# Causal attention over eight heads: rows in quads, turns joined by two sets of semaphores

## The chip, the cores and the metric

One core of a Trainium2 chip. The metric is the device time of one launch in microseconds (us). The kernel before took 4033.01 us, the median of 3 runs (4016.08 to 4039.81).

## The reference, cut to what matters

A dynamic 3x3 filter over an image makes 4096 tokens of 64 features for each of 2 images; 77 text tokens are added, then comes a linear attention with cosine and sine features, and then the block that the change is about: causal attention with 4 heads of 16 features, 4 queries (experts, `ne`) for each key head, and a small network behind it.

```python
sx = einsum('bsh,ndh->bnsd', x, hl_w) + hl_b
q = einsum('bnsd,neod->bneso', sx, wq)
k = einsum('bnsd,nod->bnso', sx, wk)
v = einsum('bnsd,nod->bnso', sx, wv)
scores = einsum('bnesd,bntd->bnest', q, k) * d ** 0.5 + causal
att = softmax(scores, axis=-1)
qkv = einsum('bnest,bntd->bnesd', att, v)
```

s and t run over 4173 tokens, padded to 33 tiles of 128; b and n together make 8 heads of keys and values.

## The kernel before, in words

Four stages stand ahead of or behind the attention and are not touched: the filter, the linear attention, the projections (which write keys and queries as pairs of fp16 terms to scratch in DRAM), and the network at the end. Each stage is a block in which every engine has its own list of instructions, joined by semaphores.

The attention goes head by head; one head is a *turn* of a hardware loop (`Fori(0, TURNS)`, 8 turns). A *row* i is a tile of 128 queries with its 4 experts (512 columns); it needs the key tiles j = 0 to i, so a head has 33 x 34 / 2 = 561 blocks (i, j).

- Scores: one matmul of keys' tile j (51 partitions, 0 to 50) by row i's queries into one of 4 PSUM banks (`ps_ring`), L1209; a diagonal block has two matmuls more for the mask.
- Exponentials: ScalarE reads the bank and writes `prob`, a ring of 12, L1070.
- Products: matmuls of `vhead` (32 columns: 16 values, a one for the denominator, zeros) by `prob`, L1222. Four blocks make a group, each in a quarter (32 partitions) of the array. The four quarters hold four partial sums of the same row.
- Finish of a row: ScalarE copies the bank of sums to `osum` (L1082), TensorE transposes it into another bank (the *fold*, L1229), VectorE adds the four quarters (`fsum`, L1133) and takes the reciprocal of the denominator (L1137), GpSimd multiplies (L1035).
- Maxima: the exponent needs each row's maximum first. TensorE computes the scores again, in partitions 64 to 111, as items of up to 1024 columns in two buffers of two banks (`ps_max`, L1188), VectorE reduces each (L1119) and then the row (`nmax`, L1126), GpSimd splits the result into three bf16 terms (L1025 to L1031), TensorE transposes them (L1201) and ScalarE writes them as the *bias* into three rows of the query tile (L1074), so that the score matmul subtracts the maximum itself.

The maxima of rows 0 to 7 of a head are made in the turn before (`EARLY`), with keys from `ahead`; for the first head in an *opening* ahead of the loop. The order of all this on every engine is written out by a planner in Python, `Plan`, which keeps an account of when each engine is free and appends the next step; every engine then walks the same list of steps (`follow`). Rows go in ascending order. Queries lie in 3 slots of 4 rows and `qlast`, and SP loads a slot when its last scores are done.

At the end of a turn every engine waits for its own counters to be full and adds to `head_done`; SP waits for all four, clears the 18 semaphores of the loop (`clear`) and adds to `heads_clear`, for which all wait.

```python
sp.wait_ge(head_done, done)
sp.sem_inc(turns, 1)
sp.sem_clear(range(loop_sems[0].num, loop_sems[-1].num + 1))
sp.sem_inc(heads_clear, 1)
```

## Time and profile before

| what | us |
|---|---|
| median of 3 runs | 4033.01 |
| the profiled execution | 4038.61 |
| its span, first to last instruction | 4036.8 |
| TensorE matmuls busy | 3561.7 |
| VectorE busy | 3218.7 |
| ScalarE busy | 2794.1 |
| GpSimd busy | 371.7 |
| granted TensorE clock, mean | 0.922 of full |

Busy times are the union of an engine's recorded instructions. Idle time before a group of instructions is put down to what ended it. A window of the trace is given as start and end in us from the span's start; the turns of the loop begin near 427.8, 846.1, 1269.0, 1692.3, 2112.3, 2535.2, 2955.2 and 3375.1, and the last one ends near 3797.

### The profile page before, as it was taken

Reading aid. Unit: us, or ns where it says so; the run is one execution under the profiler, and the core shown is the slowest. Engines: PE = TensorE matmul, PEld = TensorE weight load, DVE = VectorE, ACT = ScalarE, POOL = GpSimd, SP = SyncE. Lnnn points to the kernel's source line nnn. Section 1 sums busy time; section 2 is a strip of 40 time slices with the busy share of each in tenths; the row PEclk is TensorE's granted clock in tenths of the full one; section 3 lists DMA queues with packets and bytes.
Section 4 is the critical chain, followed back from the end, with each engine's and each line's share of the span. In section 5 each row is a group of like instructions: output and inputs, shape, how many; then the busy total and the mean of one; then the engine's idle time right before and its main releaser. Section 6 shows DMA issues by size and latency. Waiting matters only on the chain. (4 is left out here: it accounts for less than half of the span.)

```text
span 4036.8 us, 66837 instructions
## 1 busy us (share of the span) xinstructions
PE 3561.7 (88%) x23868; PEld 1225.1 (30%) x23871; DVE 3218.7 (80%) x3714; ACT 2794.1 (69%) x5290; POOL 371.7 (9%) x1426
## 2 busy tenths in 40 slices
PE   5586999999999999999999999999999999999813
PEld 1363322233223322332223222322232223322303
DVE  7455789867887789778977898789878987788796
ACT  3413677777777777777877788778777777777611
POOL 5000100010001000100011000100010001000000
PEclk8758899989999999999999999999999999999956
DMA  1104000000000000000000000000000000000001
GB/s 61 24 1 134 23 9 5 5 23 9 9 5 23 9 9 5 19 13 5 9 16 13 9 5 12 20 9 5 6 23 12 6 5 23 9 9 5 13 0 21
DMA packets 54335, 62.61 MB, mean 16 GB/s; under 512 B 21203, under 2 KB 48979, under 8 KB 52163
## 3 DMA queue, kind: packets, MB, share of 16 engines
q1 hardware_dynamic: 53987, 58.10, 5.0%
q8 instruction: 203, 3.33, 0.4%
q14 instruction: 145, 1.19, 0.1%
HBM read 41.67 MB, written 16.40 MB: 14 GB/s over the span
## 5 line engine op out<-in xcount | busy, mean ns | idle before, releaser
L1119 DVE TENSOR_REDUCE pmax<-ps_max 128x1 f32<-128x1024 f32 (+4 forms) x2398 | 2675.7, 1157 | 370.4 <-PE ps_max L1188 321.6
L1070 ACT ACTIVATE prob<-ps_ring 128x512 f32<-128x512 f32 x4488 | 2305.0, 611 | 499.4 <-PE ps_ring L1209 426.1
L1209 PE MATMUL ps_ring<-query,keys 51*128 51x512 f16 x4224 | 1385.6, 387 | 141.9 <-issue 35.0
L1222 PE MATMUL ps_ring<-prob,vhead 128*32 128x512 f32 x8976 | 1263.3, 632 | 0.1
L1188 PE MATMUL ps_max<-keys,query 48*128 48x512 f16 (+3 forms) x4800 | 1168.5, 346 | 6.1
L1209 PEld LDWEIGHTS ps_ring<-query,keys 51*128 51x128 f16 x4224 | 336.7, 94 | 1351.8 <-ACT prob L1070 1068.2
L1188 PEld LDWEIGHTS ps_max<-keys,query 48*128 48x128 f16 x4800 | 323.7, 94 | 215.4 <-DVE pmax L1119 147.0
L1222 PEld LDWEIGHTS ps_ring<-prob,vhead 128*32 128x32 f32 x8976 | 233.9, 111 | 351.2 <-ACT prob L1070 186.8
L1133 DVE TENSOR_REDUCE fsum<-ps_ring 128x68 f32<-128x272 f32 (+3 forms) x264 | 111.7, 423 | 227.3 <-PE ps_ring L1229 227.3
L1082 ACT ACTIVATE osum<-ps_ring 128x512 f32<-128x512 f32 (+3 forms) x264 | 157.4, 596 | 143.8 <-PE ps_ring L1222 142.7
L1074 ACT ACTIVATE query<-ps_ring 3x512 f16<-3x512 f32 x264 | 155.0, 587 | 123.8 <-PE ps_ring L1201 119.8
L1035 POOL TENSOR_TENSOR attn<-fsum,rden 128x64 f32 x264 | 77.2, 292 | 1727.2 <-DVE rden L1137 1727.2
L1025 POOL CAST mpart<-nmax 128x4 bf16<-128x4 f32 x272 | 54.5, 200 | 1300.6 <-DVE nmax L1126 1300.6
L1229 PE MATMUL ps_ring<-con,osum 128*128 128x128 f32 (+3 forms) x1056 | 167.8, 281 | 6.4 <-ACT osum L1082 6.4
L1229 PEld LDWEIGHTS ps_ring<-con,osum 128*128 128x128 f32 (+3 forms) x1056 | 108.5, 140 | 183.5 <-issue 125.3
L1188 PE MATMUL ps_max<-ahead,query 48*128 48x128 f16 (+3 forms) x648 | 110.7, 287 | 24.3 <-DMA query<-queries_scratch 20.6
L1201 PE MATMUL ps_ring<-identb,mpart 128*32 128x128 bf16 x1088 | 113.4, 230 | 7.9 <-POOL mpart L1031 5.5
L1201 PEld LDWEIGHTS ps_ring<-identb,mpart 128*32 128x32 bf16 x1088 | 71.3, 99 | 130.6 <-ACT prob L1070 85.6
L1209 PE MATMUL ps_ring<-qlast,keys 51*128 51x512 f16 x264 | 89.7, 384 | 8.9 <-ACT prob L1070 4.3
L1403 PE MATMUL ps<-con,mix 128*128 128x128 f32 x33 | 7.4, 388 | 88.7 <-DVE mix L1331 88.4
L1211 PE MATMUL ps_ring<-mask_r,mask_a 64*128 64x256 bf16 x264 | 75.4, 286 | 0.0
L1188 PE MATMUL ps_max<-keys,qlast 48*128 48x512 f16 (+1 forms) x288 | 74.8, 362 | 0.3
(200 smaller groups left out, 1935.2 us busy)
## 6 DMA issues: line engine op xcount, KB each, us to landing
query<-queries_scratch SPq DMA_DIRECT2D x402, 64.0 KB, 2.5
queries_scratch<-part SPq DMA_DIRECT2D x4, 2112.0 KB, 6.6
keys<-keys_scratch SPq DMA_DIRECT2D x36, 128.0 KB
keys<-keys_scratch SPq DMA_DIRECT2D x36, 64.0 KB
keys_scratch<-part SPq DMA_DIRECT2D x1, 2112.0 KB, 6.7
con<-packed_dram SPq DMA_DIRECT2D x1, 2068.0 KB, 9.7
x_sb<-x_dram SPq DMA_DIRECT2D x2, 1024.0 KB, 8.5
tokens_scratch<-acc SPq DMA_DIRECT2D x8, 256.0 KB, 2.0
```

Of the source, the lines that this page charges most:

```text
L1035: nc.gpsimd.tensor_tensor(attn[:, i, bass.ds(h, 1), :].rearrange("p a (e f) -> p (a e) f", e=NE), fsum[:, i % 2, :, 0:HD], rden[:, i % 2, ...
L1070: nc.scalar.activation(prob[:, n % NP, :], ps_ring[plan.bank_of[step]][:, :], ACT.Exp, scale=float(HD) ** 0.5 / PRODUCT).then_inc(exp_done, 1)
L1074: nc.scalar.activation(queries_of(i)[BIAS:BIAS + 3], ps_ring[plan.bank_of[step]][BIAS:BIAS + 3, :].rearrange("p (e s) -> p e s", e=NE), AC ...
L1082: nc.scalar.activation(osum[0:k, i % 2, :], ps_ring[plan.bank_of[("sums", i)]][0:k, :], ACT.Copy)\
L1119: nc.vector.tensor_reduce(dst, src, AX.X, ALU.max).then_inc(max_read, 1)
L1133: nc.vector.tensor_reduce(fsum[:, i % 2, :, :], o[:, :, 0:HD + 1, 0:min(4, i + 1)], AX.X, ALU.add)\
L1188: last = nc.tensor.matmul(ps_max[n % 2][:, col0:col0 + w], queries_of(i)[UP:UP + TERMS3, e], source[UP:UP + TERMS3, key0:key0 + w], start= ...
L1201: last = nc.tensor.matmul(bank[BIAS:BIAS + 32, e * P:(e + 1) * P], mpart[:, n % 2, e * 32:(e + 1) * 32], identb[:, :], start=True, stop=True)
L1209: last = nc.tensor.matmul(o, keys[0:KM, j * P:(j + 1) * P], queries_of(i)[0:KM], start=True, stop=(j < i))
L1211: nc.tensor.matmul(o[:, :, 0:64], mask_a[0:UP, :], mask_r[0:UP, :, :], start=False, stop=False)
L1222: last = nc.tensor.matmul(bank[32 * q:32 * q + 32, :], vhead[:, jj, :], prob[:, nblock[(ii, jj)] % NP, :], start=(jj < 4), stop=(jj + 4 > ii))
L1229: last = nc.tensor.transpose(bank[:, e * P:e * P + k], osum[0:k, i % 2, e * P:(e + 1) * P], const("ident", 0, k, 0, k))
```

## The change

- Rows are taken in *quads*: row 0 alone, then 1 to 4, 5 to 8 and so on to 29 to 32, odd quads in ascending order, even ones in descending order (`row_order`). Each row of a quad has a quarter of the array for itself. A group of products takes one block from each quarter; when a quarter's row is done, it goes on with a row of the next quad (`groups`), so each pair of quads fills all four quarters to the end.
- The finish is made once for a quad: 9 copies, folds and reciprocals for a head instead of 33. There is nothing to add up; VectorE multiplies right out of the folded bank into `attn`, with one instruction for an ascending quad and four for a descending one. GpSimd's product is gone.
- The maxima made ahead are those of the first 16 rows in that order (0 to 12, 16, 15, 14) instead of 8.
- Two sets of semaphores (`signals`), used by turns in alternation. SP clears the set of the turn before while the present one runs. The last two groups of products of a head and its last finish are done in the next turn (`CARRY`, `PREVIOUS`). The turns are written out as: first turn, a loop of 3 rounds of two turns, and a closing turn that makes no maxima for a next head.
- Queries lie in 5 slots and `qfirst`; the pieces of keys are 24, 8 and 1 tiles.
- The planner's rules and constants differ: products are put in when both VectorE and ScalarE have over 1000 ns of work queued by its account.
- The maxima keep their two buffers of 1024 columns; their matmuls and reductions are the same.

```diff
-        QSLOTS = 3
-        QGROUPS = -(-TILES // 4)
-        EARLY_KEYS = 8 * P
+        QSLOTS = 5
+        QUADS = 1 + (TILES - 1) // 4
+        EARLY, FARTHEST = 16, 17
+        CARRY = 2
...
+            quad_of = lambda i: (i + 3) // 4
+            quad_rows = lambda k: range(max(0, 4 * k - 3), 4 * k + 1)
+            ascending = lambda k: k % 2 == 1
+            place = lambda i: 0 if i == 0 else (i + 3) % 4 if ascending(quad_of(i)) else -i % 4
+            row_order = [i for k in range(QUADS) for i in (quad_rows(k) if ascending(k) else reversed(quad_rows(k)))]
+            early_rows, later_rows = row_order[:EARLY], row_order[EARLY:]
+            slot_of = lambda k: (QSLOTS, 0, 1, 2, 3, 4, 0, 1, 4)[k]
...
-            rden = sb(st, "rden", [P, 2, NE])
-            fsum = sb(st, "fsum", [P, 2, NE, HD + 1])
+            rden = sb(st, "rden", [P, 4, NE])
...
+            groups = [[(0, 0)]]
+            for k in range(1, QUADS, 2):
+                quarters = [[(i, j) for i in quad_rows(k) if place(i) == q for j in range(i + 1)]
+                            + [(i, j) for i in quad_rows(k + 1) if place(i) == q for j in range(i + 1)] for q in range(4)]
+                groups += [list(members) for members in zip(*quarters)]
+            blocks = [b for members in groups for b in members]
...
+                        fed = vector - base > self.QUEUED
+                        crowded = starts["score"] == never and n_score < self.weights
+                        if ready and (fed and scalar - base > self.QUEUED or crowded or whole and (fed or ready[0] != "av")):
...
+            opening = Plan([(i, NEXT) for i in early_rows], False)
+            n_turn = sum(len(max_items(i)[0]) for i in row_order)
+            rows_of_turn = [(i, CURRENT) for i in later_rows] + [(i, NEXT) for i in early_rows]
+            turn = [Plan(rows_of_turn, True, (opening.n_items + n_turn * t) % 2, True) for t in range(2)]
+            closing = Plan([(i, CURRENT) for i in later_rows], True, (opening.n_items + n_turn) % 2)
...
+            def all_turns(engine, follow):
+                follow(Turn(0, Head(0), turn[0], opening))
+                with engine.Fori(0, (TURNS - 2) // 2) as r:
+                    for k in range(2):
+                        head = Head(k + 1, 2, r)
+                        engine.wait_ge(clears, head.times(1))
+                        follow(Turn(k + 1, head, turn[(k + 1) % 2], turn[k % 2]))
+                engine.wait_ge(clears, TURNS - 1)
+                follow(Turn(TURNS - 1, Head(TURNS - 1), closing, turn[(TURNS - 2) % 2]))
...
+                    def clear(t):
+                        then, rows = t.then, len(t.before.rows)
+                        sp.wait_ge(t.now.passed, 4)
+                        for signal in (then.row_max, then.max_split, then.bias_mm, then.bias_in):
...
+                        sp.sem_clear(range(then.all[0].num, then.all[-1].num + 1))
+                        sp.sem_inc(clears, 1)
...
+                        if leaves:
+                            sp.wait_ge(t.then.max_mm, t.before.n_items)
+                            load_ahead(next_head)
+                            sp.wait_ge(qk_mm, quad_end[0])
+                            load_queries(next_head, 0)
+                        for quad in range(QSLOTS + 1, QUADS - 1):
+                            sp.wait_ge(qk_mm, quad_end[quad_before(quad, False)])
+                            load_queries(t.head, quad)
+                        if leaves:
+                            sp.wait_ge(qk_mm, quad_end[quad_before(3, True)])
+                            load_queries(next_head, 3)
+                            clear(t)
+                            sp.wait_ge(qk_mm, quad_end[quad_before(4, True)])
+                            load_queries(next_head, 4)
+                        sp.wait_ge(qk_mm, quad_end[quad_before(QUADS - 1, False)])
+                        load_queries(t.head, QUADS - 1)
+                        if leaves:
+                            for quad in (1, 2):
+                                sp.wait_ge(qk_mm, quad_end[quad_before(quad, True)])
+                                load_queries(next_head, quad)
+                            for piece in range(3):
+                                sp.wait_ge(qk_mm, piece_free[piece])
+                                load_keys(next_head, piece)
+                            load_queries(next_head, QSLOTS)
...
+                    def follow(t):
+                        if not t.after_opening:
+                            pool.wait_ge(t.then.av_mm, len(groups))
                         for i0, i1 in ((0, 4), (4, TILES)):
                             nc.gpsimd.tensor_copy(
                                 vhead[:, i0:i1, 0:HD].unsqueeze(1),
-                                values[:, bass.ds(h, 1), i0 * HD:i1 * HD].rearrange("p a (i f) -> p a i f", f=HD)).then_inc(v_in, 1)
-                        follow(turn, h)
...
-                                nc.vector.tensor_reduce(fsum[:, i % 2, :, :], o[:, :, 0:HD + 1, 0:min(4, i + 1)], AX.X, ALU.add)\
-                                    .then_inc(sum_done, 1)
...
+                                folded = ps_ring[plan.bank_of[("fold", i, 0, at)]][:, :].rearrange("p (e q f) -> p q e f", e=NE, q=4)
+                                dve.wait_ge(s.fold_mm, i + 1)
+                                if i >= 1:
+                                    dve.wait_ge(s.divided, i)
+                                elif not t.after_opening:
+                                    dve.wait_ge(t.then.divided, QUADS)
+                                nc.vector.reciprocal(rden[:, 0:n_rows(i), :], folded[:, 0:n_rows(i), :, HD]).then_inc(s.rec_done, 1)
+                            elif kind == "scale":
+                                s = t.signals_of(at)
+                                head = t.head.plus(-1) if at == PREVIOUS else t.head
+                                folded = ps_ring[plan.bank_of[("fold", i, 0, at)]][:, :].rearrange("p (e q f) -> p q e f", e=NE, q=4)
+                                dve.wait_ge(s.rec_done, i + 1)
+                                rows = quad_rows(i)
+                                runs = [(rows[0], len(rows), 0)] if ascending(i) else [(row, 1, place(row)) for row in rows]
+                                for row, count, q in runs:
+                                    last = nc.vector.tensor_tensor(
+                                        attn[:, row:row + count, bass.ds(head.times(1), 1), :].rearrange("p q a (e f) -> p q (a e) f", e=NE),
+                                        folded[:, q:q + count, :, 0:HD],
+                                        rden[:, q:q + count, :].unsqueeze(3).to_broadcast([P, count, NE, HD]), ALU.mult)
+                                last.then_inc(s.divided, 1)
...
+                        if t.after_opening:
+                            pe.wait_ge(then.bias_in, EARLY)
...
+                                    q = place(ii)
+                                    last = nc.tensor.matmul(ps_ring[plan.bank_of[("sums", quad_of(ii), at)]][32 * q:32 * q + 32, :], vhead[:, jj, :],
+                                                            prob[:, nblock[(ii, jj)] % NP, :], start=(jj == 0), stop=(jj == ii))
...
+                                k = 32 * n_rows(i)
                                 for e in range(NE):
-                                    last = nc.tensor.transpose(bank[:, e * P:e * P + k], osum[0:k, i % 2, e * P:(e + 1) * P],
+                                    last = nc.tensor.transpose(bank[:, e * P:e * P + k], osum[0:k, t.sums_slot(i, at), e * P:(e + 1) * P],
...
```

## Rows read from the trace of the kernel before

**Rows 1.** The page's first part: busy time, share of the span and instructions.
```profile
PE 3561.7 (88%) x23868; PEld 1225.1 (30%) x23871; DVE 3218.7 (80%) x3714; ACT 2794.1 (69%) x5290; POOL 371.7 (9%) x1426
```

**Rows 2.** Timeline of TensorE near the end of a turn (start, us, what).
```profile
1673.40 0.39 PE L1209 MATMUL ps_ring<-qlast,keys 51*128 51x512 f16 x1
1673.40 0.39 PE L1188 MATMUL ps_max<-ahead,query 48*128 48x512 f16 x1
1673.62 0.38 PE L1209 MATMUL ps_ring<-qlast,keys 51*128 51x512 f16 x1
```

**Rows 3.** Busy time by window: opening, third turn, what follows the turns.
```profile
core 0: us, PE busy (x) PEld busy (x) DVE busy (x) ACT busy (x) POOL busy (x), PEclk, DMA share, GB/s
...
396.50:427.80 31.30, 25.43 (x121) 11.66 (x122) 23.09 (x30) 4.81 (x9) 6.54 (x33) 0.50 0.19 49
...
1269.00:1692.30 423.30, 401.46 (x2787) 125.70 (x2787) 348.67 (x396) 326.83 (x628) 37.35 (x167) 0.96 0.04 11
...
3797.00:4037.00 240.00, 74.98 (x453) 56.87 (x453) 179.95 (x126) 51.62 (x85) 0.29 (x1) 0.63 0.05 10
```

**Rows 4.** Busy time in tenths of the third turn, columns as in Rows 3.
```profile
1269.00:1311.30 42.30, 37.63 (x252) 14.50 (x256) 28.33 (x42) 30.02 (x56) 5.31 (x22) 0.87 0.10 28
...
1523.00:1565.30 42.30, 40.98 (x284) 11.78 (x286) 38.55 (x41) 34.28 (x67) 2.22 (x10) 1.00 0.00 1
```

**Rows 5.** Third turn, by line: busy us, mean ns, idle us before and its releasers.
```profile
L1119 DVE TENSOR_REDUCE pmax<-ps_max 128x1 f32<-128x1024 f32 (+5 forms) x297 | 331.7, 1158 | 44.2 <-PE ps_max L1188 40.7 <-PE ps_max L1194 2.1
L1070 ACT ACTIVATE prob<-ps_ring 128x512 f32<-128x512 f32 x561 | 288.1, 611 | 63.6 <-PE ps_ring L1209 53.5 <-PE ps_ring L1212 9.5
...
L1082 ACT ACTIVATE osum<-ps_ring 128x512 f32<-128x512 f32 (+3 forms) x33 | 19.7, 596 | 18.2 <-PE ps_ring L1222 18.1
...
L1133 DVE TENSOR_REDUCE fsum<-ps_ring 128x68 f32<-128x272 f32 (+3 forms) x33 | 14.0, 423 | 29.3 <-PE ps_ring L1229 29.3
```

**Rows 6.** The same turn on VectorE, shapes apart.
```profile
L1133 DVE TENSOR_REDUCE fsum<-ps_ring 128x68 f32<-128x272 f32 x30 | 13.1, 436 | 26.8 <-PE ps_ring L1229 26.8
...
L1137 DVE RECIPROCAL rden<-fsum 128x4 f32<-128x4 f32 x33 | 5.6, 169 | 0.0
...
L1133 DVE TENSOR_REDUCE fsum<-ps_ring 128x68 f32<-128x68 f32 x1 | 0.2, 219 | 0.0
```

**Rows 7.** By line in the middle of that turn, 1438 to 1650 us.
```profile
L1119 DVE TENSOR_REDUCE pmax<-ps_max 128x1 f32<-128x1024 f32 (+5 forms) x163 | 185.7, 1182 | 16.5 <-PE ps_max L1188 15.3 <-PE ps_max L1194 0.4
...
L1133 DVE TENSOR_REDUCE fsum<-ps_ring 128x68 f32<-128x272 f32 x12 | 5.2, 434 | 4.3 <-PE ps_ring L1229 4.3
```

**Rows 8.** Timelines between third and fourth turn: VectorE, ScalarE, GpSimd (start, us, what).
```profile
1688.71 0.17 DVE L1126 TENSOR_REDUCE nmax<-pmax 128x4 f32<-128x12 f32 x1
...
1696.69 2.42 DVE L1119 TENSOR_REDUCE pmax<-ps_max 128x1 f32<-128x1024 f32 x2 [5.63 <-PE ps_max L1188]
...
1695.72 1.28 ACT L1070 ACT_TABLE_LOAD   x1 [4.41 <-issue]
...
1692.31 0.74 POOL L1054 COPY vhead<-values 128x64 f32 x2 [0.78 <-SPq L974]
```

**Rows 9.** Timeline of ScalarE near the end of that turn.
```profile
1671.43 2.06 ACT L1070 ACTIVATE prob<-ps_ring 128x512 f32<-128x512 f32 x4 [0.73 <-PE ps_ring L1209]
1673.82 2.06 ACT L1070 ACTIVATE prob<-ps_ring 128x512 f32<-128x512 f32 x4 [0.33 <-PE ps_ring L1209]
1676.10 0.59 ACT L1074 ACTIVATE query<-ps_ring 3x512 f16<-3x512 f32 x1 [0.22 <-PE ps_ring L1201]
1676.71 2.06 ACT L1070 ACTIVATE prob<-ps_ring 128x512 f32<-128x512 f32 x4
```

**Rows 10.** Timeline of VectorE in the opening: the ends of rows 6 and 7.
```profile
419.03 0.17 DVE L1126 TENSOR_REDUCE nmax<-pmax 128x4 f32<-128x12 f32 x1
...
424.63 0.17 DVE L1126 TENSOR_REDUCE nmax<-pmax 128x4 f32<-128x12 f32 x1
```

**Rows 11.** Timeline of SP's queue: one load of a query slot.
```profile
1660.95 4.72 SPq L961 DMA_DIRECT2D query<-queries_scratch  x6
```

637 lines of the change are left out of this document (357 added, 280 removed).

## Prediction

> **What bounds the kernel now.** I read the profile from the outside in: the totals, then busy time by stage, then one head in tenths, then the idle time before each group inside that head. By the totals TensorE looks like the bound, with 88% [rows 1]. But scores sit on its partitions 0 to 50 and maxima on 64 to 111, a score and a maximum's matmul of 512 columns each start in the same 10 ns and the next such pair 0.22 us later, while one is recorded at 0.39 us [rows 2]; so its busy time is no sum of work done one after the other. The stages matter more: the opening takes 31.3 us, what follows the turns 240.0 us, and the eight turns lie between 427.8 and 3797.0: 3369 us, 421.1 each [rows 3]. In the third of them, of 423.3 us, VectorE is busy for 348.7 us and ScalarE for 326.8 [rows 3]. VectorE is nearest to its limit, and its idle time, 74.6 us a turn, is what there is to win. The tenths show where that lies: VectorE is busy 28.3 of the first 42.3 us, but 38.6 in the seventh [rows 4]. The groups tell why: of a turn's idle time, 44.2 us stand before the reductions that read maxima (TensorE came late) and 29.3 us before the 33 reductions of folded sums [rows 5].
>
> **What the change takes away.** Three things of VectorE's time.
>
> (a) The finish of rows. Now 33 reductions `fsum` take 14.0 us [rows 5], and 33 reciprocals of 169 ns 5.6 us [rows 6]: 19.6 us a turn. After it 9 quads are left: 9 reciprocals, and products that read the folded bank in PSUM themselves: 4 of 256 elements in ascending quads, 16 of 64 in descending ones, 1 for row 0. The trace has no product of that shape; the nearest rows are the `fsum` reductions of 272 and of 68 elements, 436 and 219 ns [rows 6]. I take those: 9 x 0.17 + 4 x 0.44 + 17 x 0.22 = 7.0 us. VectorE's work becomes 348.7 - 19.6 + 7.0 = 336 us a turn. The bounds are 5 us (products as cheap as a reciprocal) and 11 us (all at 436 ns), so 334 to 340. GpSimd loses 33 products, which nobody waited for.
>
> (b) The wait before a finish. It is 29.3 us for 33 now [rows 5], but in the middle of the turn only 4.3 us for 12, or 0.36 each [rows 7]; rows are long there and their ends far apart. Quads end as far apart as that, so 9 x 0.36 = 3 us (none to 9 x 0.9 = 8 us).
>
> (c) The stop between heads. The last maximum of one head is ready at 1688.71, the first reduction of the next starts at 1696.69 [rows 8]: 8 us, in which VectorE has 0.6 us of work. Two sets of semaphores remove it: the next head's score and maxima matmuls stand in TensorE's queue right behind the last ones, two groups of products are carried over, and SP clears the old set while scores run. What is late next there? The keys of the next head: their first piece, 24 tiles, comes free 28 scores before the end (17 us at 0.6 us), and its four DMAs take 3 us to issue at the rate of six in 4.72 [rows 11]. The added wait on GpSimd, for the last products of the head before `vhead` is overwritten, holds up the splits of the turn's first two rows, whose maxima take over 8 us of VectorE (row 13 alone has 14 blocks of 0.59 us); it costs nothing.
>
> In the stop GpSimd starts at 1692.31, as soon as the set is cleared, but ScalarE at 1695.72 and VectorE later still [rows 8]: 3.4 us go by after the release in engines whose loop body is long. The Trainium skill ("Runtime: NRT & Kernel Launch", Instruction fetch mechanics) says that a taken branch to a page outside the window forces a fetch before execution can go on. By that rule the loop that is left, of two turns by three rounds, would keep 2 of the 7 such pauses, 7 us in all against none if the pause is only the cleared semaphores' doing; both ends are inside the range.
>
> **What bounds a turn then.** TensorE still starves VectorE at times, because it goes through products, biases and folds in one queue with the maxima, and only two buffers lie between. In the middle of a turn that costs 16.5 us beside 185.7 us of reductions [rows 7]. A turn has 331.7 us of them [rows 5], so 16.5 x 331.7 / 185.7 = 29.5 us. A turn is then 336 + 3 + 29.5 = 369 us. The other stream gives nearly the same: near the end of a turn, where VectorE isn't in the way, ScalarE's groups of four exponentials start 2.39 us apart (2.06 us of work, 0.33 us waiting for scores), and 2.89 us where a bias copy stands between [rows 9]; a copy of sums takes 0.6 [rows 5]. 141 groups x 2.39 + 33 x 0.5 + 9 copies of sums x 0.6 = 359 us. So neither stream can do much better, and neither is far over. From below: half of the starving goes, because products wait until both engines have over 1000 ns queued in the planner's account, 354 us, less if (a) is cheap, 350. From above: only (c), (a) and half of the waits of (b) are won, 421.1 - 7.4 - 12.6 - 15 = 386 us.
>
> **What the change adds.** The opening now has the maxima of 16 rows, 0 to 12 and 14 to 16, where it had rows 0 to 7: 139 blocks of 512 columns for 36. Nothing runs beside it. Row 7, of 8 blocks, now takes 5.6 us from one `nmax` to the next [rows 10], 0.70 us a block; pure reductions are 331.7 / 561 = 0.59. At 0.65, 139 x 0.65 = 90 us, and 3 us more since TensorE waits for all 16 biases before the first score: 93 us (83 to 100), for 31.3.
>
> That work is paid back in the last turn, which has no next head: 422 blocks instead of 561. VectorE would need 336 x 422 / 561 = 253 us; ScalarE bounds it: 141 x 2.39 + 17 x 0.5 + 9 x 0.6 = 351, 352 us with the last fold (330 to 365).
>
> **Sum.** The first reduction starts near 396.5 (what is before isn't touched); 93; 7 turns x 369 = 2583; 352; the 240.0 behind the turns. That is 3664.5 us of span. The profiled execution took 1.8 us more than its span and 5.6 us more than the median of the three runs, so 3660 us.
>
> **The query slot.** Descending quads need their query slot early: the next head's rows 8 to 5 use the slot of rows 25 to 28, free only at score 441 of 561; their maxima come after 437 of 561 blocks. Its six loads take 4.7 us to issue [rows 11]. If both streams went in step, each turn would stop for 7 to 9 us. Since an exponential costs ScalarE 288.1 / 561 = 0.51 us [rows 5] and a block of maxima 0.59, the scores run ahead, and I put this at nothing; 9 x 7 = 63 us is inside the range.
>
> **Rivals.**
> Forecast, 3660 us, own range 3600 to 3720: chance 0.52.
> The stops go but TensorE starves VectorE as over the whole turn now (386 us a turn, from above): 3664.5 + 7 x 17 = 3783, 3778 us. For it: the first tenth of a turn has 14 us idle, twice the stop [rows 4]. Against it: it also holds the finishes of the shortest rows, which come closest together. Chance 0.20.
> Better: 350 us a turn, 3664.5 - 133 = 3531, 3526 us. For it: fewer folds, reads and switches free TensorE and ScalarE both. Against it: ScalarE's 359. Chance 0.14.
> The boundary doesn't go: keys or the cleared set come late, and 7.4 us stay 7 times: 3712 us. Chance 0.07.
> Slower: the slot wait above, where it turns into a loop: a quad needs the biases of four rows before its first score, the next rows' maxima need a slot that only finished scores free, so both streams take turns instead of overlapping. It would have to cost 53 us a turn (422 instead of 369) to bring the time to 4033; from there the change loses. ScalarE is idle for 96 us of a turn now [rows 3], so the overlap that could be lost is large enough, but 16 rows of lead speak against it. Chance 0.04, for some 4100 us.
> No gain, within 0.5% (about 20 us; the runs lie 24 us apart, so about what can be told from no change): 0.03.
>
> The range takes in half of the better case and half of the starved one, beside all others that are faster: 3525 to 3795. Faster 0.93, same 0.03, slower 0.04.
>
> **What would show it.** (a) `fsum` gone, 9 reciprocals a head and VectorE busy for 334 to 340 us a turn. (b) Idle before them a few us a turn. (c) No gap of 5 us on VectorE between heads, except perhaps at two branches. Opening of 83 to 100 us; last turn shorter than the others by some 17 us with ScalarE as its bound. Wrong if idle before the reductions of maxima is far from 29 us a turn, or if the queries' loads stand among the releasers.

## The result and the profile after

The kernel after took 3875.99 us (median of 4 runs, 3849.99 to 3884.68), the kernel before beside it on the same chip 4035.2 us (4 runs). The ratio is 0.96 (95% interval 0.955 to 0.9649). The forecast was 3660 us, its range began at 3525 and ended at 3795: the direction was right, and the gain of 159 us is two fifths of the 373 us that the steps promised.

The first parts of the page of the kernel after (beside [rows 1]) show less work on every engine. VectorE's fell by 78 us, and since the span fell by 156 (4036.8 to 3880.4), its idle time by another 78:

```profile
PE 3421.0 (88%) x22983; PEld 1128.5 (29%) x22983; DVE 3140.7 (81%) x3396; ACT 2685.8 (69%) x5083; POOL 289.2 (7%) x1130
...
PEclk8758589998999899989998999899989998999956
```

Busy time by window answers to [rows 3] (columns as there: the window, its length, PE, PEld, DVE, ACT and POOL busy with counts, granted clock, DMA share, GB/s). The windows are the opening, the first, third and fourth turn, the last turn and what follows.

```profile
396.90:499.70 102.80, 85.47 (x311) 27.86 (x313) 85.77 (x95) 10.69 (x17) 13.81 (x66) 0.50 0.10 29
499.70:893.40 393.70, 377.17 (x2691) 112.37 (x2687) 342.36 (x357) 314.59 (x606) 27.14 (x133) 0.97 0.04 12
1291.00:1690.90 399.90, 378.53 (x2691) 112.77 (x2691) 341.65 (x360) 313.85 (x604) 27.82 (x134) 0.96 0.04 12
1690.90:2086.70 395.80, 378.25 (x2691) 112.72 (x2691) 341.49 (x360) 313.64 (x604) 27.84 (x134) 0.97 0.04 12
3278.00:3640.40 362.40, 346.44 (x2367) 96.85 (x2367) 254.22 (x264) 301.47 (x583) 14.66 (x70) 0.99 0.02 4
3640.40:3880.40 240.00, 77.27 (x472) 57.48 (x468) 180.62 (x129) 52.26 (x87) 0.00 (x0) 0.63 0.04 9
```

From the first exponential of a head to that of the next, the seven turns take 392.0, 396.3, 400.2, 395.8, 400.0, 395.3 and 396.0 us, 396.5 on the mean. Against the sum of the prediction:

| stage | forecast | measured |
|---|---|---|
| up to the first exponential | 396.5 + 93 = 489.5 | 499.7 |
| seven turns | 2583 (369 each) | 2775.7 (396.5 each) |
| last turn | 352 | 365.0 |
| behind the turns | 240.0 | 240.0 |
| span | 3664.5 | 3880.4 |

The last two rows are divided at 240.0 us before the end, as they were before; the stage behind the attention is as long as it was. So 193 of the 216 us between the sum and the span lie in the seven turns. The groups of the third turn (busy us, mean ns, idle us before and its releasers) answer to [rows 5]:

```profile
L1245 DVE TENSOR_REDUCE pmax<-ps_max 128x1 f32<-128x1024 f32 (+4 forms) x297 | 331.4, 1160 | 51.9 <-PE ps_max L1335 47.9 <-PE ps_max L1341 2.3
L1204 ACT ACTIVATE prob<-ps_ring 128x512 f32<-128x512 f32 x561 | 289.9, 606 | 48.0 <-PE ps_ring L1385 37.9 <-PE ps_ring L1388 9.3
L1385 PE MATMUL ps_ring<-query,keys 51*128 51x512 f16 x560 | 179.9, 383 | 7.3 <-ACT prob L1204 4.2 <-DVE attn L1288 0.2
L1405 PE MATMUL ps_ring<-prob,vhead 128*32 128x512 f32 x1122 | 153.2, 621 | 4.1 <-issue 3.5 <-POOL vhead L1167 0.6
```

The wait before the finishes went as forecast: 29.3 us for 33 of them became 5.4 us for 9 reciprocals and their products. The wait before the reductions of maxima did not: 44.2 us became 51.9, where the prediction has 29.5. How a turn is cut out moves such a figure, because the wait at the boundary of two heads (5.6 us before, 4.7 or 8.4 after) falls into the one turn or the other, or into both. So here is the mean of the seven turns between first exponentials, each wait counted once, in the turn in which its reduction starts (us of VectorE's time):

| part of a turn | before | forecast | after |
|---|---|---|---|
| VectorE busy | 348.7 | 336 | 341.5 |
| wait before reductions of maxima | 43.4 | 29.5 | 47.7 |
| wait before finishes | 28.3 | 3 | 5.4 |
| other waits | 1.1 | 0 | 1.3 |
| turn | 421.6 | 369 | 396.5 |

The wait that was to fall by 14 us rose by 4. Even in the like stretch of the turn from which the prediction took its rate (there 16.5 us beside 185.7 us of reductions [rows 7]) it is higher now, from 1457 to 1669 us of the kernel after:

```profile
L1245 DVE TENSOR_REDUCE pmax<-ps_max 128x1 f32<-128x1024 f32 (+5 forms) x167 | 184.3, 1146 | 22.1 <-PE ps_max L1335 19.6 <-PE ps_max L1341 1.7
```

The tenths of the third turn ([rows 4] before) show where it waits:

```profile
1288.10:1328.10 40.00, 37.34 (x264) 11.96 (x261) 32.46 (x39) 30.57 (x60) 2.63 (x12) 0.97 0.08 22
1328.10:1368.10 40.00, 39.04 (x266) 11.36 (x266) 31.99 (x37) 30.56 (x60) 2.23 (x11) 0.96 0.04 12
...
1488.20:1528.20 40.00, 39.38 (x282) 10.97 (x283) 37.06 (x39) 34.62 (x67) 1.64 (x8) 1.00 0.04 11
...
1568.20:1608.30 40.10, 38.52 (x312) 13.75 (x310) 31.64 (x40) 33.47 (x65) 6.51 (x32) 1.00 0.04 11
...
1648.30:1688.30 40.00, 30.06 (x166) 8.77 (x160) 29.91 (x32) 14.05 (x28) 3.29 (x16) 0.72 0.14 39
```

VectorE idles 2.9 us of 40 in the sixth tenth, but 7.5 and 8.0 us in the first two, 8.5 in the eighth and 10 in the last. The end of the turn has a new shape. ScalarE runs out of scores 26 us before the next head's first exponential, while the last two rows of maxima go on alone (start, us, what):

```profile
1662.37 0.59 ACT L1188 ACTIVATE query<-ps_ring 3x512 f16<-3x512 f32 x1 [0.24 <-PE ps_ring L1348]
1672.28 0.59 ACT L1188 ACTIVATE query<-ps_ring 3x512 f16<-3x512 f32 x1 [9.32 <-PE ps_ring L1348]
1681.86 0.59 ACT L1188 ACTIVATE query<-ps_ring 3x512 f16<-3x512 f32 x1 [8.99 <-PE ps_ring L1348]
1688.30 1.57 ACT L1204 ACTIVATE prob<-ps_ring 128x512 f32<-128x512 f32 x3 [5.85 <-PE ps_ring L1388]
```

In the same stretch the granted clock of TensorE falls to 0.50, the lower of its two levels, 1.2 GHz, as its busy share falls from 97% to between 69 and 84%:

```profile
1640.00:1660.00 20.00, 19.38 (x145) 5.71 (x147) 17.82 (x19) 17.60 (x34) 1.65 (x8) 1.00 0.10 31
1660.00:1665.00 5.00, 3.44 (x23) 1.19 (x19) 4.97 (x6) 2.71 (x6) 0.82 (x4) 1.00 0.12 27
1665.00:1670.00 5.00, 3.79 (x14) 1.05 (x14) 4.83 (x6) 0.00 (x0) 0.00 (x0) 0.63 0.21 57
1670.00:1675.00 5.00, 4.21 (x14) 1.00 (x12) 4.49 (x6) 0.59 (x1) 0.82 (x4) 0.50 0.16 45
1675.00:1680.00 5.00, 3.65 (x14) 1.10 (x12) 4.94 (x6) 0.00 (x0) 0.00 (x0) 0.50 0.00 0
1680.00:1685.00 5.00, 0.59 (x4) 0.35 (x4) 0.00 (x0) 0.59 (x1) 0.82 (x4) 0.50 0.21 53
...
1690.00:1695.00 5.00, 4.29 (x29) 1.40 (x21) 2.30 (x7) 2.78 (x6) 0.75 (x2) 0.98 0.08 17
```

VectorE is busy there up to 1680. Then it waits, for the last row's bias, the first scores and the maxima behind them in TensorE's queue (at the end of the second, third and fourth turn):

```profile
1288.14 2.35 DVE L1245 TENSOR_REDUCE pmax<-ps_max 128x1 f32<-128x1024 f32 x2 [4.66 <-PE ps_max L1335]
...
1679.81 0.17 DVE L1253 TENSOR_REDUCE nmax<-pmax 128x4 f32<-128x16 f32 x1
1688.36 2.36 DVE L1245 TENSOR_REDUCE pmax<-ps_max 128x1 f32<-128x1024 f32 x2 [8.38 <-PE ps_max L1335]
...
2079.28 0.17 DVE L1253 TENSOR_REDUCE nmax<-pmax 128x4 f32<-128x16 f32 x1
2084.11 2.36 DVE L1245 TENSOR_REDUCE pmax<-ps_max 128x1 f32<-128x1024 f32 x2 [4.66 <-PE ps_max L1335]
```

From the last `nmax` of a head to the first reduction of the next, 8.0 us went by at the boundary of [rows 8]. Now it is 4.8 us, and 8.6 and 8.9 at the two boundaries at which the loop jumps back (the end of the third and of the fifth turn). Over the seven boundaries that is 57.3 us before and 41.6 after. So most of the gap that was to go is still there, though the stop in the code is gone.

### The profile page after: what moved, and what is told of

Its sections match the earlier page's. It is cut to its first block and busy times, and to the rows that moved or that the text cites. A ratio compares the mean times of both kernels' runs of the same rounds, so it can differ in the third digit from the quotient of the medians.

```text
span 3880.4 us, 60155 instructions
## 1 busy us (share of the span) xinstructions
PE 3421.0 (88%) x22983; PEld 1128.5 (29%) x22983; DVE 3140.7 (81%) x3396; ACT 2685.8 (69%) x5083; POOL 289.2 (7%) x1130
## 5 line engine op out<-in xcount | busy, mean ns | idle before, releaser
L1245 DVE TENSOR_REDUCE pmax<-ps_max 128x1 f32<-128x1024 f32 (+5 forms) x2376 | 2651.8, 1160 | 403.5 <-PE ps_max L1335 351.8
L1385 PE MATMUL ps_ring<-query,keys 51*128 51x512 f16 x4480 | 1438.2, 384 | 63.7 <-ACT prob L1204 39.3
L1335 PE MATMUL ps_max<-keys,query 48*128 48x512 f16 (+3 forms) x4000 | 1000.2, 350 | 21.6 <-DVE pmax L1245 17.6
L1335 PE MATMUL ps_max<-ahead,query 48*128 48x512 f16 (+3 forms) x1632 | 383.3, 353 | 34.8 <-DVE pmax L1245 26.4
L1335 PEld LDWEIGHTS ps_max<-keys,query 48*128 48x128 f16 x4000 | 247.8, 94 | 248.2 <-DVE pmax L1245 210.0
L1335 PEld LDWEIGHTS ps_max<-ahead,query 48*128 48x128 f16 x1632 | 111.8, 100 | 178.5 <-DVE pmax L1245 148.7
L1279 DVE RECIPROCAL rden<-ps_ring 128x16 f32<-128x16 f32 (+1 forms) x72 | 17.7, 245 | 109.3 <-PE ps_ring L1413 109.0
L1340 PE MATMUL ps_max<-mask_r,mask_a 64*128 64x256 bf16 x264 | 76.1, 288 | 0.0
L1341 PE MATMUL ps_max<-mask_r,mask_b 64*128 64x256 bf16 x264 | 75.0, 284 | 0.0
L199 PE MATMUL ps_tap<-rpart,wpart 128*128 128x512 bf16 x144 | 51.5, 473 | 23.6 <-DVE prod L283 21.4
L1388 PE MATMUL ps_ring<-mask_r,mask_b 64*128 64x256 bf16 x264 | 72.0, 273 | 0.0
```

The costliest lines, as they stand in the source:

```text
L1245: nc.vector.tensor_reduce(dst, src, AX.X, ALU.max).then_inc(s.max_read, 1)
L1335: last = nc.tensor.matmul(ps_max[buffer][:, col0:col0 + w], queries_of(i)[UP:UP + TERMS3, e], source[UP:UP + TERMS3, key0:key0 + w], start ...
L1340: nc.tensor.matmul(o[:, :, 64:P], mask_a[UP:P, :], mask_r[UP:P, :, :], start=False, stop=False)
L1341: last = nc.tensor.matmul(o[:, :, 0:64], mask_b[UP:P, :], mask_r[UP:P, :, :], start=False, stop=True)
L1385: last = nc.tensor.matmul(o, keys[0:KM, j * P:(j + 1) * P], queries_of(i)[0:KM], start=True, stop=(j < i))
L1388: last = nc.tensor.matmul(o[:, :, 64:P], mask_b[0:UP, :], mask_r[0:UP, :, :], start=False, stop=True)
```

## The experiments

All are edits of the kernel after. Turns are compared (mean of the seven between first exponentials, 396.5 us in the kernel after), since whole times also carry up to 28 us of the stages before the attention (last section). "Wait" is the idle time before the reductions of maxima, the mean of the same seven turns, 47.7 us in the kernel after. A measurement without a ratio is a single timed run with its profile; two runs of one and the same code (`unrolled` and `unrolled_again`, below) have turns of 392.5 and 393.0 us, so differences under some 1 us a turn are not told from none.

**Is the boundary the cost?** `stop` puts a wait for the head before back, on all engines but SP:

```diff
+ def follow(t):
+   if not t.after_opening and engine is not nc.sync:
+     engine.wait_ge(t.then.exp_done, total)
+     engine.wait_ge(t.then.max_read, t.before.n_items)
+     engine.wait_ge(t.then.bias_in, len(t.before.rows))
+   walk(t)
```

> Every engine but SP waits at the start of each turn after the first until all exponentials, all reductions of maxima and all biases of the turn before are done; the two sets of semaphores and the carried products stay. It puts the stop back alone. If joining the turns is worth what the prediction gave it (7.4 us each): 7 x 7.4 = 52 us longer, 3928 us. If the streams have already come apart by the end of a turn, as the trace shows (the last exponential lies 28 us before the end of the turn), the stop costs under 2 us a turn: 3876 to 3890 us.

Measured: 3857.11 us, turns 396.7 us. The whole time lies under both forecasts because the stages before the attention took 28 us less in this run; the turns meet the second. The wait for the other head costs 0.2 us a turn; VectorE's gap at a boundary without a jump is 5.9 us with it for 4.7 without. Not all of the old stop is back, though: in the kernel before SP cleared the semaphores inside it, and a jump followed at all seven boundaries, where the kernel after has two. The clearing is not priced by any run; the jump is, by 3.7 us of VectorE's gap (below). In the kernel after, the heads hardly overlap at their boundary, although no semaphore forbids it.

`pace` lets the planner issue a score only when the maxima have done their share of columns, so that both end together:

```diff
...
+ if n_chunk < len(chunks) and starts["chunk"] < never and n_score > 8 \
+         and n_score / total > columns_done / columns_all + 0.01:
+     starts["score"] = max(starts["score"], starts["chunk"] + 1)
...
```

> Same work; the planner holds back a score when the share of scores placed is over 1% above the share of maxima columns placed, so that scores don't end 22 us before the turn does. If the stretch without scores at the end of a turn is what keeps the turn long: 8 to 20 us less a turn, 380 us, the whole 3740 to 3810 us. If VectorE's idle time comes from products wherever they stand, and it is fully at work in that stretch (19.2 of 20 us), the turn stays within 5 us of 396 us, the whole within 35 us of 3876.

Measured: 3848.37 us, turns 396.2 us, wait 49.3. The last exponential now ends 8.6 us before the turn does, for 22.5, and nothing is gained: the stretch in which maxima run alone is not what makes the turn long.

**Which engine bounds the turn?** Three cuts, each alone and in pairs: the exponentials take 128 of 512 columns (`exp_quarter`), the reductions a quarter of theirs (`red_quarter`), every second group of products 128 of 512 columns (`products_half`). These kernels leave work out and do not compute the reference.

```diff
- nc.scalar.activation(prob[:, n % NP, :], ps_ring[...][:, :], ACT.Exp,
+ nc.scalar.activation(prob[:, n % NP, 0:P], ps_ring[...][:, 0:P], ACT.Exp,
...
- src, dst = ps_max[buffer][:, 0:item.width], pmax[:, slot, e0, u0:u0 + 1]
+ src, dst = ps_max[buffer][:, 0:item.width // 4], pmax[:, slot, e0, u0:u0 + 1]
...
+ narrow = i % 2 and all(0 < jj < ii for ii, jj in members)
+ w = P if narrow else BANK
```

> ScalarE takes the exponential of 128 of the 512 columns only (the others stay at 1); products still read all 512. ScalarE then has about 0.25 instead of 0.51 us for each. Theory C: the turn falls by far, to under 370 us. Theories A and B: scores run ahead of the maxima and stop earlier before the end of the turn, and the turn stays within 385 to 400 us; the last turn, which ScalarE bounds, falls from 362 to under 330 us.

> VectorE reduces only the first quarter of each group of columns in every item of maxima, so it has about 105 instead of 331 us of reductions a turn; the exponent's scale is a thousandth so that nothing overflows. What is left out is three quarters of the maximum; matmuls and exponentials are all there. Theories A and B (VectorE and its supply set the turn): the turn falls to what the stream of scores needs, 359 us by the cadence of 2.39 us for four exponentials, or 350 to 372; the whole to 3480 to 3650 us, the opening by over 30 us. Theory C: the turn stays at 390 us or more.

> Every second group of products, where it neither begins nor ends a row, has 128 instead of 512 columns; that leaves out three quarters of some 60 of 141 groups' work, so some 40 us a turn of TensorE, with less effect on its clock than the bf16 products had (exponent's scale a thousandth). Theory D, and A with it: the turn falls by 20 to 40 us, to 355 to 375 us, if the granted clock stays over 0.9. If the products are not what starves VectorE: under 10 us a turn.

> Both cuts at once: reductions of a quarter of the columns and exponentials of 128 of 512 columns (exponent's scale a thousandth); all matmuls stay, in the same order. What is left of a turn is what TensorE's queue takes by itself in the written order. Theory D (the order of matmuls in one queue is itself a bound near the turn's length, since scores and maxima go side by side only where the order puts them so): the turn stays at 340 to 375 us, not much under the 382 us that each cut gave alone. Theory E (TensorE has slack, and each engine alone bounded the others by turns): the turn falls to under 320 us, near 127 us of pairs + 143 us of products + 15 us of folds and biases.

> The kernel after with two cuts at once: the exponentials take 128 of their 512 columns (as in the run with a quarter of the exponentials), and in every second group the value products between the first and the last tile take 128 of 512 columns. The output is therefore not the reference's. VectorE's work stays whole, 341 us a turn. Alone the cuts gave turns of 381.5 us and 383.3 us for 396.5. Theory A (the turn is long because pairs of scores and products stand in one queue of TensorE, and VectorE waits 31 to 34 us with either cut, while the products or the banks of the exponentials hold that queue): with both cuts VectorE hardly waits any more, and the turn comes down to its own work and its finishes, about 341 + 5 + 10 = 356 us (350 to 362), idle before the reductions of maxima 8 to 18 us. Theory B (the two cuts take away separate small costs, which add): 396.5 - 15.0 - 13.2 = 368 us, idle before the reductions 18 to 26 us. Theory C (VectorE waits for a reason that neither touches, the handing over of a buffer of maxima): 378 to 382 us, idle 30 us and more.

> The kernel after with the reductions of maxima over a quarter of their columns (exponentials scaled so that they stay finite) and in every second group the value products between the first and the last tile at 128 of 512 columns. The output is therefore not the reference's. ScalarE's work stays whole. Alone the cuts gave turns of 383.7 us and 383.3 us for 396.5. Theory A (one queue of TensorE, in which every stream waits for the others): the turn comes down to ScalarE's own stream of 2.39 us a group, 359 us and a short end, 360 to 368 us. Theory B (the cuts add): 396.5 - 12.8 - 13.2 = 370.5 us. Theory C (with the reductions gone ScalarE's cadence is all that is left, products do not matter): 380 to 384 us.

| kernel | time, us | turn, us | gain a turn | wait, us |
|---|---|---|---|---|
| after | 3875.99 | 396.5 | | 47.7 |
| exp_quarter | 3757.24 | 381.5 | 15.0 | 37.1 |
| red_quarter | 3739.91 | 383.7 | 12.8 | |
| products_half | 3768.08 | 383.2 | 13.3 | 38.5 |
| both_quarter (exp and red) | 3397.21 | 337.1 | 59.4 | |
| exp_q_products_half | 3691.3 | 378.2 | 18.3 | 34.4 |
| red_q_products_half | 3629.97 | 363.3 | 33.2 | |

(With the reductions cut, VectorE has so little to do that its wait says nothing.) The single cuts are misses of every theory: each gave 13 to 15 us, where the theories had either 20 us and more or 11 and less. `both_quarter` came out 3 us under the range of theory D, and far under the 382 us of the single cuts, to which D had tied it; E, with under 320, missed by more.

The pairs are what tells. Without the reductions' work and with fewer products the turn comes to 363.3 us, near ScalarE's own 359 as the prediction worked it out. With both VectorE and ScalarE unloaded it stops at 337.1, and there TensorE is busy nearly throughout (windows of two turns of `both_quarter`):

```profile
1156.20:1496.00 339.80, 332.75 (x2693) 111.53 (x2691) 130.10 (x360) 161.81 (x604) 27.60 (x134) 0.97 0.05 14
1496.00:1831.70 335.70, 332.34 (x2693) 111.07 (x2691) 129.95 (x360) 161.77 (x604) 27.57 (x134) 0.98 0.05 14
```

So TensorE's queue in its written order needs at most some 337 us by itself, VectorE works for 341.5, ScalarE needs 359 by its cadence (work of 314 and its regular short waits), and together they take 396.5. Read from below: with both consumers light the turn is 337.1, with ScalarE's work whole 383.7 (`red_quarter`), with VectorE's whole 381.5 (`exp_quarter`), with both 396.5. The first consumer costs 44 to 47 us, the second 13 to 15 more. That is why one cut gives so little and two give 59. That every stream waits for the others in one shared queue (theory A of the runs with two cuts) fits `red_q_products_half`, 363.3 in its 360 to 368. `exp_q_products_half` is a miss of it, though. ScalarE and half of the products are out of the way, VectorE's work is whole, and it was to come down to 356 us; it took 378.2, with a wait of 34.4, the third theory's values: VectorE waits for a reason that neither cut touches, such as the handing over of one of the two buffers of maxima. The groups of its fourth turn:

```profile
L1246 DVE TENSOR_REDUCE pmax<-ps_max 128x1 f32<-128x1024 f32 (+5 forms) x297 | 327.1, 1159 | 35.4 <-PE ps_max L1336 34.0 <-PE ps_max L1342 0.9
...
L1205 ACT ACTIVATE prob<-ps_ring 128x128 f32<-128x128 f32 x562 | 139.6, 277 | 159.8 <-PE ps_ring L1386 135.6 <-PE ps_ring L1389 20.4
```

35 us of VectorE's wait for TensorE stay with ScalarE idle for 160. They sit in few places: inside the third turn, the boundaries left out, that run has 30 waits of over 0.05 us before reductions, 29.6 us in all, and seven of over 1 us make up 17.7 of it. The kernel after has 74, 42.3 us, five of over 1 us making up 15.4 (the kernel before 75, 37.8 us, eight of over 1 us making up 10.5). The cuts took away the short waits and left the long ones. A long one of the kernel after, on TensorE and then on VectorE:

```profile
1303.94 0.39 PE L1335 MATMUL ps_max<-keys,query 48*128 48x512 f16 x1
1304.26 2.78 PE L1405 MATMUL ps_ring<-prob,vhead 128*32 128x512 f32 x24
1306.98 0.39 PE L1385 MATMUL ps_ring<-query,keys 51*128 51x512 f16 x1
1306.98 0.39 PE L1335 MATMUL ps_max<-keys,query 48*128 48x512 f16 x1
```

```profile
1301.54 3.48 DVE L1245 TENSOR_REDUCE pmax<-ps_max 128x1 f32<-128x1024 f32 x3
1307.43 4.62 DVE L1245 TENSOR_REDUCE pmax<-ps_max 128x1 f32<-128x1024 f32 x4 [2.42 <-PE ps_max L1335]
```

Three groups of products stand in a row (24 records; a single group has 8), TensorE spends 2.78 us on them, and the two buffers of maxima hold no more than two reductions of 1.16 us. The written order of the kernel before has no such threes; in that of the kernel after they stand at 8 places, which is two in each turn, since four turns are written out. In the third turn the waits of 2.42 and 3.93 us follow them, and those of 4.73 and 3.30 us follow three groups with the transposes of a bias among them. This looked like the cause, and `apart` tests it: no second group of products right behind a first while VectorE has little ahead.

```diff
+ again = self.steps and whole and kind == "av" and vector - base < 1200.0 and starts["chunk"] < base + self.NEAR
+ if again and ready[0:1] == ["av"]:
+     kind = "chunk"
```

> The kernel after with one rule more in the planner: products of a second group do not follow the first at once while VectorE has under 1.2 us of reductions ahead and a chunk of scores for the maxima may start within 0.3 us; that chunk comes first. In the written order of TensorE three groups of products in a row are then gone (8 places in the code of the kernel after, none in that before) and two in a row as well (13 places). Theory A (the longest waits of VectorE, 5 of over 1 us in the middle turn, 15.4 us in all where the kernel before had 7.6 us, come from these rows of products, and the two short buffers of maxima do not bridge them): idle before the reductions falls from 51.9 us to 40 to 46 us, turns from 396.5 to 386 to 392 us. Theory B (a chunk issued alone loses its partner, and TensorE's queue gets as much longer as VectorE gains): turns 395 to 400 us, idle before the reductions unchanged within 3 us.

Measured: 3911.14 us, turns 400.6 us, wait 52.8. The theory that these places cost the time fell: the threes are gone but for one in the last turn, and the turn is 4.1 us longer, just over the rival's 395 to 400. The waits were only spread: ten of over 1 us, 20.0 us in all, inside its third turn. A likely reason is that a chunk of maxima issued without a score beside it costs TensorE a pair's time; the runs do not show it apart.

**Do the products hold the queue?** `products_bf16` makes probabilities and values bf16, which shortens the products without a change of order.

```diff
- vhead = sb(st, "vhead", [P, TILES, 32])
+ vhead = sb(st, "vhead", [P, TILES, 32], bf16)
- prob = sb(st, "prob", [P, NP, BANK])
+ prob = sb(st, "prob", [P, NP, BANK], bf16)
```

> Prob and vhead are kept in bf16, so that a group of four products occupies TensorE for one pass of 512 columns instead of four (about 0.22 us instead of 0.87); results are coarser, nothing else changes. Theory A (VectorE starves because products stand between the maxima in TensorE's queue): idle time before the reductions of maxima falls from 52 us a turn to 15 to 25, the turn from 397 to some 365 us, the whole to 3610 to 3670 us. Theory B (VectorE's time is its own work and the latency from TensorE to it, whatever stands between): the idle time stays over 40 us and the whole over 3820 us. Theory C (ScalarE's exponentials set the turn): ScalarE's stream is as long as before, the whole stays within 20 us of 3876.

Measured: 3837.37 us, turns 389.6, wait 43.6. These are theory B's values, and still the run is inconclusive as a test of the products. From one start to the next on TensorE, products took 68 us a turn for 143, but score and maxima pairs 303 for 237, and the granted clock was 0.66 to 0.76 in the turns for 0.96. How much of the longer pairs is the clock and how much is waiting that moved there is not told apart; but the two turns at 0.75 and 0.76 took 381.5 and 382.5 us, and the two at 0.66 took 394.7 and 394.3. So the clock took a good part of what the products gave back.

**What did the planner's rule and the finishes bring?** `old_rule` gives the planner back its old condition for products; `finish_x4` does each read of sums, transpose, reciprocal and product of a quad four times, so that there are 36 finishes' worth of work, about as many as the kernel before had rows.

```diff
- fed = vector - base > self.QUEUED
+ room = starts['chunk'] - base
...
- if ready and (fed and scalar - base > self.QUEUED or crowded or whole and (fed or ready[0] != "av")):
+ if ready and (room > 400 or crowded or whole and not (ready[0] == "av" and room < self.NEAR)):
```

> The planner's rule of before for when a product, fold or bias is put in (room over 400 ns before the next maxima may start, or 11 blocks waiting) in the new kernel; all else as after. If the new rule is what left VectorE as starved as before: the old one gives a turn shorter by over 5 us. If the rule hardly matters: within 5 us of 396 us a turn. If the new rule brought a part of the gain: 400 to 412 us a turn.

> Every finish of a quad is made four times (copies of the sums, folds, reciprocals, products; three of the four write to scratch), so 36 instead of 9 a turn, the number that the kernel before had for its 33 rows, but bunched. Added work a turn: ScalarE 27 x 0.60 = 16 us, TensorE 108 transposes x 0.11 = 12 us, VectorE some 27 x 0.25 + 63 x 0.26 = 23 us at most. If quads' finishes are where the gain of 25 us a turn is: the turn goes from 396 to 415 to 435 us. If only the spread of finishes over the turn cost time before, and not their number: under 405 us.

Measured: `old_rule` 3944.21 us, turns 403.6, wait 58.4, so the rule is worth 7.1 us a turn. `finish_x4` 4189.23 us, turns 428.7: 32 us a turn lost, more than the 25 that the change as a whole gained (421.6 to 396.5). Of the 32, 14 are work of VectorE (355.7 us a turn for 341.5), 12 are wait before the reciprocals (16.0 for 4.0) and 8 wait before the reductions (55.3); the products wait a little less. The run does not undo the change, since its finishes stand four in a row and not spread; but with the 23 us by which the wait before finishes fell, it points to the 9 finishes for 33 as the place where the gain is.

**How far must one head run ahead?** `early14` has 14 rows of the next head in the opening and beside the running head, where the kernel after has 16.

```diff
- EARLY, FARTHEST = 16, 17
+ EARLY, FARTHEST = 14, 17
```

> The maxima of rows 15 and 14 are made in their own turn, not ahead: 108 instead of 139 blocks in the opening. The opening costs 0.73 us a block as measured, so 31 x 0.73 = 23 us less there. If the last turn has room for those maxima (VectorE is busy for 254 of its 362 us), it grows by under 6 us, and the turns stay at 396 us: some 18 us less in all from the first reduction to the end. If the lead of 16 rows is what lets the scores run freely, each turn grows by over 5 us.

Measured: 3958.08 us. The opening shrank by 19.8 us (31 blocks of 512 columns at 0.64 us) and ScalarE's gap at a boundary from 22.5 to 1.9 us; still the turns took 401.2 us, 4.7 more and so just short of the second forecast, and the last one 427.2 for 366.4 (both up to the end of the last exponential), where under 6 us more had been expected. The last turn explains itself by the clock. Its windows:

```profile
3570.00:3590.00 20.00, 19.70 (x141) 5.66 (x140) 18.91 (x18) 17.81 (x36) 0.81 (x4) 1.00 0.00 1
3590.00:3610.00 20.00, 14.12 (x74) 4.28 (x72) 10.36 (x12) 5.76 (x12) 0.81 (x4) 0.73 0.00 1
3610.00:3630.00 20.00, 20.00 (x68) 3.23 (x70) 0.00 (x0) 11.70 (x23) 0.00 (x0) 0.50 0.00 1
3630.00:3650.00 20.00, 20.00 (x68) 2.88 (x62) 0.00 (x0) 11.01 (x22) 0.00 (x0) 0.50 0.00 0
```

and what ScalarE waited for before that:

```profile
3605.11 0.59 ACT L1188 ACTIVATE query<-ps_ring 3x512 f16<-3x512 f32 x1 [9.51 <-PE ps_ring L1348]
```

The last row's bias comes 9.5 us late, because the maxima of that row are still being reduced. Between 3596 and 3599 TensorE is busy for 1.2 of 3 us, the clock falls to its lower level, and there TensorE itself is the bound: 22 exponentials in 20 us for 34 in the kernel after. TensorE is busy throughout the windows behind it, and yet the clock does not come back in the 110 us that are left. At the boundary of two heads in the kernel after it does: 0.50 from 1670 to 1690, 0.98 from 1690 to 1695 (rows above). What makes the difference no run shows. `pace_unrolled14` joins this lead with `pace` and unrolled turns:

> The three edits that do no harm together: scores paced, no loop, 14 rows ahead. Sum of parts: 1.4 x 7 + 8 + 18 = some 36 us less than after, 3840 us median, ratio to before 0.945 to 0.957. If the paced turn needs the lead of 16 rows, it is no faster than after (0.96).

Measured: 3928.46 us (6 runs), ratio 0.9738 (0.97 to 0.9776), a miss of the 0.945 to 0.957 expected; turns 397.3, last turn 427.1 with the clock at 0.50 in the same way. The two rows of lead that cost 20 us in the opening are worth 61 in the last turn.

**What does the loop cost?** `unrolled_again` writes the six middle turns out.

```diff
- with engine.Fori(0, (TURNS - 2) // 2) as r:
+ for r in range((TURNS - 2) // 2):
      for k in range(2):
-         head = Head(k + 1, 2, r)
+         head = Head(k + 1 + 2 * r)
```

> The kernel after with its six middle turns written out in place of a loop of three passes over two turns; nothing else differs. Its single run took 3825.97 us, its turns 392.5 us for 396.5. Theory A (the loop costs about 4 us at each of the boundaries with a jump and 3 to 4 us in the turns of the loop): ratio to the kernel before 0.940 to 0.955, turns 392 to 393 us, which is below the kernel after by 28 us or 0.7%. Theory B (the single run was short because its stages before the attention were, and the loop costs only its two jumps, 8 us in all): ratio 0.955 to 0.962.

> The planner's rule of the run before (products of two groups kept apart) with the six middle turns written out. Written out alone the turns took 392.7 us and the kernel 3841.7 us, ratio 0.955 to the kernel before. Theory A (both gains stand): turns 382 to 388 us, ratio 0.935 to 0.950. Theory B (the rule gives nothing): turns 391 to 396 us, ratio 0.950 to 0.962.

Measured: `unrolled_again` 3841.7 us (4 runs, ratio 0.9548, 0.9475 to 0.962; one run of the same code before it, `unrolled`, took 3825.97 with all seven turns within 392.1 to 392.7), turns 393.0, six of the seven within 392.3 to 392.7 and one of 395.9. The ratio's interval overlaps that of the kernel after; the turns do not leave doubt, 3.5 us each and 8 us at a turn with a branch. Of the versions that compute the whole and were run more than once it is the fastest (`products_bf16`, coarser and run once, has shorter turns). `apart_unrolled` took 3869.37 us (ratio 0.9596, 0.9547 to 0.9646) with turns of 395.3 us: its rule loses here too.

## Why the prediction was wrong

**The finish of rows, (a):** the mechanism was right: no `fsum`, 9 reciprocals a head. The two shapes of product took 220 and 425 ns where 219 and 436 were taken from neighbours. But VectorE's work fell by 7.0 us, not by 12.6: it is 341.6 us a turn, outside the 334 to 340. The step that failed is the subtraction. The busy time of a group is the union of its own records, and records of different groups overlap at their ends: VectorE's four groups of the turn before sum to 356.9 us, yet VectorE is busy for 348.7. In the turn after they sum to 343.8, so the sum fell by the 13 us forecast, but half of that had been overlap. Short instructions behind others fill little of their own.

**The wait before a finish, (b):** right, 5.4 us for 3 forecast, with the bound at 8. It is the largest thing won: 23 us a turn on the mean.

**The stop between heads, (c):** half wrong. Of waits on the other head only 0.6 us of TensorE for the new values is left (`vhead` in the groups above), and neither keys nor query slots stand among the releasers, as forecast. But its removal was put at 7.4 us a turn. The gap at the boundary shrank by 2.2 us on the mean (57.3 to 41.6 us over seven), and the five of seven jumps that are gone can account for all of that (5 x 3.7 = 18.5 us for 15.7, an estimate from the gaps with and without a jump); `stop` shows that the wait for the other head's counters is worth 0.2. The step that failed is what is late next: not the keys, but the last bias. The last two rows of maxima run on alone, their bias passes through GpSimd, TensorE and ScalarE, and the next head's first scores and maxima stand behind it in TensorE's queue, so VectorE still waits 4.7 us. Where `early14` makes ScalarE's gap short (1.9 us), VectorE's is still 3.3 us at such a boundary. Since `pace` gains nothing by letting the scores end later, the work just moves within the turn.

**The branch:** at the start of the fourth turn TensorE waits for nothing that the profile shows, as ScalarE did in [rows 8]:

```profile
1685.31 1.93 PE L1405 MATMUL ps_ring<-prob,vhead 128*32 128x512 f32 x8 [3.49 <-issue]
```

The gap of VectorE in the rows of the result is 3.7 us longer there than at its neighbours, and the third and the fifth turn, which end at such a place, take 4 us more. By the rule of the Trainium skill ("Runtime: NRT & Kernel Launch", Instruction fetch mechanics) that a taken branch out of the window forces a fetch, these two should be the ones with a jump; the trace agrees, and unrolling makes them equal to the rest. It also took 3.5 us off the turns of the loop without a jump, which that rule does not tell. The first turn of the kernel after, which stands outside the loop, already has the short length, 392.0 us; what of the loop costs the others was not tried.

**What bounds a turn:** this is the step that failed. Of the 27.5 us by which a turn exceeds 369 on the mean, 18.2 are the wait before the reductions of maxima, 5.5 are (a)'s and 2.4 (b)'s. The wait before the reductions of maxima was carried over from the middle of the turn, 16.5 us beside 185.7 [rows 7], to the whole of it: 29.5. The trace of before had the whole turn's 44.2 in [rows 5], and the text put the difference down to what the change removes. It removed nothing of it: counted alike over seven turns, the wait went from 43.4 to 47.7 us. The prediction had named this wait, far from 29 us, as the sign of being wrong. Nor did the middle keep its rate: 22.1 us beside 184.3 us of reductions, for 16.5 beside 185.7. After the change VectorE idles about three times as much in both ends of the turn and in the eighth tenth as in the sixth. The runs also showed why the two bounds, 369 for VectorE and 359 for ScalarE, could not be taken for the turn itself: both streams are fed by one queue in written order that needs some 337 us alone, and either stream with that queue takes 382 to 384 us, 396.5 with the other beside it. By which handing over they hold each other up stays open (below). The rival with starving over the whole turn gave 386; even its price was too low, since it still took off 7.4 us for the stop and the whole of (a). Its own total, 3778 us, lay inside the range; the measured 3876 lies beyond it and beyond all the faster rivals.

**The opening:** 102.8 us for 93, over the bound of 100. VectorE's last `nmax` there ends at 495.9, 99.0 us after the start, or 0.71 us a block for the 0.65 taken: VectorE is busy for 85.8 us, and waits before the reductions add 11.6 from the second on. By `early14` 31 blocks fewer save 19.8 us, 0.64 each, so the rate held for the late rows and the first ones cost more (3.4 us go by before the second reduction). The last bias and the loading of ScalarE's table take the other 3.8.

**The last turn:** 365.0 for 352, at the very end of its range. ScalarE is its limit only from 3567, when the maxima are done, and then at exactly 2.39 us a group as forecast; before it the streams hold each other up as in every turn.

**Still open:** which of the waits before the reductions a better order of TensorE could remove. Of spreading the products (`apart`, +4.1 us a turn), evening the streams (`pace`, -0.3) and a smaller lead (`early14`, +4.7) none gave anything. Deeper buffering of maxima, the rival that `exp_q_products_half` leaves standing, was not tried, nor more banks for the scores.

## What to carry to other kernels

A waiting rate from the smooth middle of a stage must not be scaled to the whole of it: take the wait of the whole stage and subtract only what the removed operation itself released. (Here that would have given 336 + 3 + 44 = 383 us a turn: nearer, and still 13 short, because the same wait grew.) Where two engines are both fed by a third in one written order, and all three are busy for some 80% of it or more, the stage's length is none of their own sums; removing work from one gave 13 to 15 us here, from two 59. Having fewer places where one engine waits for a chain through the others (9 finishes for 33) went with 23 us less wait; of the stop that everyone can see in the timeline 2 us a turn went.

## What the runs showed of the hardware that was not expected

The first reduction of maxima comes at 365 to 377 us in some executions and at 395 to 403 in others, of kernels whose code up to there is the same (but for one fill of a tile in some). The time lies in the scan of the linear attention. Between 212 and 242 us, in the kernel after and then in `stop`:

```profile
212.00:242.00 30.00, 30.00 (x136) 24.55 (x135) 11.32 (x38) 1.79 (x3) 0.00 (x0) 0.50 0.00 1
```

```profile
212.00:242.00 30.00, 27.64 (x218) 22.43 (x218) 17.29 (x62) 2.39 (x4) 0.00 (x0) 1.00 0.01 1
```

TensorE does 136 matmuls at the lower clock where it does 218 at the higher. At the lower level it is busy for all of the 30 us and the clock stays down. This two-way start is 28 us of a time of 3850, more than most of the differences studied here, and it is why turns were compared and not times. In the last turn of `early14` a stall of 9.5 us ended at the lower level, and the turn took 61 us more. In `products_bf16`, where the products took 75 us a turn less of TensorE, the granted clock was 0.66 to 0.76. A smaller load need not do that: `products_half` took some 35 us a turn off the products (143 to 108 us from one start to the next) and kept 0.96, and `both_quarter` with TensorE busy for 332.7 of 337.1 us had 0.97. What decides between the levels these runs do not show.
